# Local attention layers of a Trainium2 kernel: row maxima subtracted on GpSimd, and a new order of the x transposes, the gates and Gelu

## The chip, the cores and the metric

The kernel runs on one core of one Trainium2 chip. The metric is the device time of one execution in microseconds. The engines are PE (TensorE, matmuls and transposes), DVE (VectorE), ACT (ScalarE), POOL (GpSimd) and SP (which issues most DMAs).

## The reference

The program computes eight blocks on x of 16 sequences x 256 tokens x 128 channels. The change touches one of them, `_L2_ffn_ref`: six layers, each a local attention and a gated feed-forward, both with a residual.

```python
def local_attention(q, k, v):              # window 32, looks at its own and the window before
    sim = jnp.einsum('bhwie,bhwje->bhwij', bq, bk2) * QK_SCALE
    sim = jnp.where(mask, -jnp.finfo(sim.dtype).max, sim)
    attn = jax.nn.softmax(sim, -1)
    out = jnp.einsum('bhwij,bhwje->bhwie', attn, bv2)
def attn_layer(x, Wqkv, qs, ksc, Wo):      # 16 heads of 64
    q = l2norm(q) * qs; k = l2norm(k) * ksc
    q = q * cos * scale + rotate_half(q) * sin * scale
    k = k * cos * inv + rotate_half(k) * sin * inv
    out = local_attention(q, k, v)
    return out @ Wo
def ffn_layer(x, g, bln, W1, b1, W2, b2):
    xn = (x - mu) / jnp.sqrt(var + 1e-05) * g + bln
    a, gate = jnp.split(xn @ W1 + b1, 2, -1)
    return a * jax.nn.gelu(gate, approximate=False) @ W2 + b2
for i in range(6):
    x = attn_layer(shift_tokens(x), ...) + x
    x = ffn_layer(shift_tokens(x), ...) + x
```

## The kernel before

The whole network is one program of stages. The stage `local_layers` (L782) runs the six layers as 6 x 16 = 96 passes g, one sequence per pass, 95 of them in a hardware loop on each engine and the last written out behind it. There is no scheduler: each engine has its own instruction stream, written by hand in `start`, `iteration` and `finish`, and semaphores tie the streams together. A pass works at several sequences at once: the attention of sequence g, the projections of the next one, and the feed-forward of earlier ones.

A pass has two halves, o = 0 and o = 1, for heads 0 to 7 and 8 to 15; h = 2g + o. In both halves PE runs, in this order:

- `project_rows` (L1007): two projections of x to q and k rows, into two PSUM banks; `scores` (L1037): 128 small matmuls; `project_rows` again, each of which needs the bank back from ACT's square and DVE's sine product;
- `project_v` (L1013), four matmuls; in the first half then `output` (L1076) and `give` (L1112), the output and down projections; in the second `gates` (L1093, L1098, the gate projection);
- `turn_probs` (L1049), 8 transposes of the probabilities, and `turn_qk` (L1023), 16 transposes of rotated q and k;
- in the first half `turn_normed` (L1086), in the second `ups` (L1093, L1098, the up projection);
- `weigh` (L1063): 128 small matmuls, probabilities by v;
- only at the end of the pass, `turn_x` (L998): two transposes of the staged rows of sequence g + 2 into PSUM bank 7 (`f_p`), which gates, ups and turn_normed use too.

ACT takes results out of PSUM: `square` (L1188, for the norms of q and k), `move_v` (L1192), `exps` (L1204, the exponents in place in `probs`), `move_probs` (L1209), `move_qk` (L1198), `move_normed` (L1221), `move_heads` (L1214), `open_gates` (L1227, L1231: three Gelus into `gate`), `move_x` (L1180, L1181: two copies, bank 7 to `x`). Gelu is in another table set than Exp and needs an ACT_TABLE_LOAD; so does the first square of a pass.

DVE rotates (L1286 by cosine, L1290 by sine), sums squares (L1295), runs Newton steps for the norms (L1304 to L1311), and does the softmax in `shift_scores`: per half and e = 0, 1 a mask addition out of PSUM (L1319), the row maximum (L1323) and the subtraction of it (L1325), then in `invert_sums` the sum (L1331) and the reciprocal (L1333). `hide_rows` (L1363) multiplies gates and up projection.

POOL adds the two products of the rotation (`add_sin`, L932), multiplies by the norms (L939) and multiplies the exponents by the inverse sums (`weight`, L946); it also copies the windows of x (L959).

PE's `project_rows` of the next pass waits for `x_moved`, that is for ACT's two copies of x. Each engine runs its stream strictly in order; a wait stops all that stands behind it.

Of the kernel before, what the change touches and what calls it, by code (L numbers as in the profile page):

```python
# [27 lines left out]
ALU = mybir.AluOpType  # L28
# [753 lines left out]
def local_layers(core, name, t, y, base, w, fw, gains):  # L782
# [29 lines left out]
    with ExitStack() as ctx:  # L812
# [20 lines left out]
        eps, rstd = sb("eps", [P, 2]), sb("rstd", [P, 2])  # L833
        normed_rows, normed_t = sb("normed_rows", [P, 2, D]), sb("normed_t", [P, SEQ])
        gate, hidden = sb("gate", [P, 3, SEQ]), sb("hidden", [P, 3, SEQ])
        rows_p, t_p, s_p = core.banks[0:2], core.banks[2:4], core.banks[4:6]
# [11 lines left out]
        def f_fill(g):  # L848

            return 4 * g + 2 if not isinstance(g, int) or g <= LAST else 4 * LAST + 2 + 3 * (g - LAST)  # L850

        def rows_of(b):
# [14 lines left out]
        with nc.Block() as block:  # L867
# [60 lines left out]
            def _(pool):  # L928
# [5 lines left out]
                def norm(u, s):  # L934
                    pool.wait_ge(newton, 11 * (u + 1))
                    for n in range(4):
# [3 lines left out]
                            .then_inc(rot_ready, 1)  # L940

                def weight(h):
                    for e in range(2):
                        pool.wait_ge(inverse_ready, 2 * h + e + 1)
                        mine = probs[e][:].rearrange("p (n k) -> p n k", k=HD)
                        nc.gpsimd.tensor_tensor(mine, mine, along(inverse[:, e, :], HD), ALU.mult).then_inc(probs_ready, 1)  # L946
# [23 lines left out]
                def iteration(g, last=False):  # L970
                    for o in range(2):
                        h = 2 * g + o
                        if not last:
                            add_sin(h + 2, o, 0)
                        weight(h)
                        if o == 0:
                            deviations(g)
                        if not last:
                            add_sin(h + 2, o, 1)
                            if o == 0:  # L980
                                for bank in range(2):
                                    pool.wait_ge(t_filled[bank], 20 * g + 12)
                                copy_window(g + 1)
                            norm(h + 2, o)
# [8 lines left out]
            def _(pe):  # L993
# [85 lines left out]
                def turn_normed(g):  # L1079
                    pe.wait_ge(normed, g + 1)  # L1080
                    if isinstance(g, int) and g > LAST:
                        pe.wait_ge(f_freed, 3 * g)
                    else:
                        pe.wait_ge(x_moved, g + 2)
                    for i in range(2):
                        last = nc.tensor.transpose(f_p[:, tile_of(i)], normed_rows[:, i, :], core.ident[:])  # L1086
                    last.then_inc(f_filled, 1)

                def hide(g, n, at):

                    pe.wait_ge(f_freed, 3 * g + n)
                    for c in range(2):
# [7 lines left out]
                def gates(g):  # L1100
                    pe.wait_ge(fw_loaded, ((g + NB - 2) >> 4) * DMA + DMA)
                    hide(g, 1, 0)

# [26 lines left out]
                def iteration(g, last=False):  # L1130
                    for o in range(2):
# [11 lines left out]
                        if o == 0:  # L1143
                            project_v(1, fill, g >> 4)
                            output(g)
                            give(g)
                        elif more:
                            pe.wait_ge(window_ready, g + 2)
                            project_v(0, fill, (g + 1) >> 4)
                        if o == 1:  # L1150
                            gates(g)
# [3 lines left out]
                        if o == 0:  # L1155
                            turn_normed(g)
                        else:
                            ups(g)
                        weigh(h, o, turned)
                    if not last:  # L1160
                        turn_x(g + 2, 3 * g + 3)

# [12 lines left out]
            def _(act):  # L1175
# [48 lines left out]
                def open_gates(g):  # L1224
                    act.wait_ge(f_filled, f_fill(g) + 2)
                    for c in range(2):
# [19 lines left out]
                def iteration(g, last=False):  # L1246
                    for o in range(2):
# [12 lines left out]
                        if more:  # L1260
                            move_v(1 - o, 3, fill)
                        if o == 1:
                            open_gates(g)
                        move_probs(fill + 2 if more else fill)
                        if more:
                            move_qk(1 - o, fill + 3)
                        if o == 0:
                            move_normed(g)
                        move_heads(h, o)
                    if not last:  # L1270
                        move_x(g + 2, f_fill(g) + 3)

# [8 lines left out]
            def _(dve):  # L1281
# [34 lines left out]
                def shift_scores(h, e):  # L1316
# [6 lines left out]
                    nc.vector.tensor_reduce(best[:, e, :], by_head(probs[e]), AX, ALU.max).then_inc(max_ready, 1)  # L1323
                    dve.wait_ge(max_ready, unit)
                    nc.vector.tensor_tensor(by_head(probs[e]), by_head(probs[e]), along(best[:, e, :], HD), ALU.subtract)\  # L1325
                        .then_inc(shifted, 1)

# [28 lines left out]
                def hide_rows(g):  # L1356

                    dve.wait_ge(f_filled, f_fill(g) + 3)
                    for c in range(3):
# [29 lines left out]
                def start():  # L1389
# [10 lines left out]
                    dve.sem_inc(ffn_added, NB)  # L1400
                    dve.sem_inc(g_freed, 1)
                    dve.sem_inc(w_loaded, DMA)
                    dve.sem_inc(fw_loaded, DMA)
# [1079 lines left out]
```

## Time and profile before

| | before |
|---|---|
| median of 3 runs | 7447.41 us (7445.93 to 7449.09) |
| the profiled execution | 7455.9 us |
| its span | 7454.2 us |
| PE busy | 6733.5 us (90%) |
| DVE busy | 5166.1 us (69%) |
| ACT busy | 4157.2 us (56%) |
| POOL busy | 2490.2 us (33%) |
| mean granted clock of PE | 0.94 |
| local layers | about 2243 to 6540 us of the span |

The span runs from the first to the last instruction of the profile; the execution's own time lies a little over it. The granted clock is the share of full speed that TensorE was allowed: 1.00 is 2.4 GHz, 0.50 is 1.2 GHz. "Idle before" an instruction is the time its engine waited, with the instruction that released it behind the arrow. Instructions of one engine overlap a little, so a start is a better mark than an end.

### The profile page before, as it was taken

How to read it: one execution, taken by the hardware profiler on the slowest of the kernel's cores; microseconds unless marked ns; L12 is line 12 of the kernel's file. 1: busy time of each engine (PE TensorE's matmuls, PEld its weight loads, DVE VectorE, ACT ScalarE, POOL GpSimd, SP SyncE). 2: the span in 40 equal slices, each digit the busy share in tenths (PEclk: the TensorE clock that was granted, in tenths of full speed). 3: DMA queues.
4: the chain of work that ended last, by engine and by line, in shares of the span. 5: the costliest groups of instructions: out<-in, count | busy, mean ns of one | idle time of the engine just before them, and what ended most of it. 6: DMA issues, size and time to landing. Idle time of an engine off the chain costs nothing. (4 is left out here: it accounts for less than half of the span.)

```text
span 7454.2 us, 217712 instructions
## 1 busy us (share of the span) xinstructions
PE 6733.5 (90%) x79314; PEld 4586.7 (62%) x79314; DVE 5166.1 (69%) x14566; ACT 4157.2 (56%) x9934; POOL 2490.2 (33%) x2527
## 2 busy tenths in 40 slices
PE   7999979999988888888888888888888888869998
PEld 5777657776655555555555555555555555557666
DVE  4555445555657777777877777778777777758378
ACT  4666637774235555555555555555555555536455
POOL 0000010000005555555555555555555555430030
PEclk9999979999989999999999999999999999979989
DMA  1000000000010000000000000000000000010210
GB/s 33 24 25 24 29 22 29 27 28 19 9 42 27 4 4 4 22 4 4 4 22 5 4 4 22 4 5 4 22 4 4 23 4 4 5 35 16 73 43 24
DMA packets 131939, 133.17 MB, mean 18 GB/s; under 512 B 40302, under 2 KB 121982, under 8 KB 130814
## 3 DMA queue, kind: packets, MB, share of 16 engines
q1 hardware_dynamic: 115454, 103.45, 4.3%
q0 software_dynamic: 7936, 24.28, 1.1%
q10 hardware_dynamic: 8448, 4.20, 0.2%
q8 instruction: 51, 0.84, 0.0%
q14 instruction: 50, 0.41, 0.0%
HBM read 55.48 MB, written 10.49 MB: 9 GB/s over the span
## 5 line engine op out<-in xcount | busy, mean ns | idle before, releaser
L932 POOL TENSOR_TENSOR l_rot<-l_rot,l_by_sin 128x512 f32<-128x512 f32 x768 | 961.1, 1272 | 586.8 <-DVE l_by_sin L1290 578.5
L1007 PE MATMUL bank<-w_w,l_x 128*128 (+1 forms) x1536 | 892.0, 692 | 218.4 <-ACT l_x L1181 202.8
L1286 DVE TENSOR_TENSOR l_rot<-bank,l_cos 128x512 f32<-128x512 f32 x768 | 520.1, 677 | 687.8 <-ACT l_squares L1188 687.5
L939 POOL TENSOR_TENSOR l_rot<-l_rot,l_norms 128x512 f32<-128x512 f32 x768 | 798.7, 1070 | 485.5 <-DVE l_norms L1311 485.5
L1188 ACT ACTIVATE l_squares<-bank 128x512 f32<-128x512 f32 x768 | 447.6, 596 | 518.7 <-DVE l_square_sums L1295 491.3
L1013 PE MATMUL bank<-w_w,l_x_windows 128*128 (+1 forms) x1536 | 721.0, 602 | 0.0
L946 POOL TENSOR_TENSOR l_probs<-l_probs,l_inverse 128x512 f32<-128x512 f32 x384 | 392.2, 1042 | 893.0 <-DVE l_inverse L1333 893.0
L486 PE MATMUL bank<-a_qk 64*128 64x256 f32 (+2 forms) x2660 | 680.1, 381 | 6.1 <-DVE a_qk L668 3.5
L1023 PE MATMUL bank<-ident,l_rot 128*128 128x128 f32 x3072 | 550.0, 327 | 93.0 <-ACT l_probs_t L1209 75.3
L1007 PEld LDWEIGHTS bank<-w_w,l_x 128*128 128x128 f32 x1536 | 257.0, 196 | 528.1 <-issue 522.9
L593 ACT ACTIVATE a_probs_t<-bank 128x512 f32<-128x512 f32 (+1 forms) x656 | 355.9, 554 | 354.1 <-PE bank L494 354.1
L1023 PEld LDWEIGHTS bank<-ident,l_rot 128*128 128x128 f32 x3072 | 399.8, 165 | 240.0 <-ACT l_probs_t L1209 120.0
L1198 ACT ACTIVATE l_qk<-bank 128x512 f32<-128x512 f32 x768 | 452.3, 597 | 153.3 <-PE bank L1023 149.8
L402 POOL DMA_DIRECT2D a_w<-in_a x23 | 13.1, 568 | 1555.2 <-PE bank L514 1432.0
L1013 PEld LDWEIGHTS bank<-w_w,l_x_windows 128*128 128x128 f32 x1536 | 260.0, 189 | 429.1 <-issue 429.0
L1290 DVE TENSOR_TENSOR l_by_sin<-bank,l_sin 128x512 f32<-128x512 f32 x768 | 523.0, 681 | 0.9 <-POOL l_rot L932 0.9
L1192 ACT ACTIVATE l_v<-bank 128x512 f32<-128x512 f32 x768 | 454.9, 592 | 102.9 <-PE bank L1013 102.9
L486 PEld LDWEIGHTS bank<-a_qk 64*128 64x128 f32 (+1 forms) x2660 | 411.0, 188 | 135.3 <-issue 91.8
L1295 DVE TENSOR_REDUCE l_square_sums<-l_squares 128x8 f32<-128x512 f32 x768 | 487.3, 676 | 0.0
L716 DVE TENSOR_REDUCE a_neg_max<-bank 128x1 f32<-128x256 f32 x780 | 295.0, 420 | 270.5 <-PE bank L486 262.3
L1214 ACT ACTIVATE l_heads_t<-bank 128x512 f32<-128x512 f32 x384 | 208.4, 595 | 392.4 <-PE bank L1063 392.4
L1037 PEld LDWEIGHTS bank<-l_qk 64*32 64x32 f32 x24576 | 292.0, 120 | 215.6 <-issue 215.6
(264 smaller groups left out, 14459.2 us busy)
## 6 DMA issues: line engine op xcount, KB each, us to landing
a_x<-normed_t SPq DMA_DIRECT2D x320, 128.0 KB, 2.0
l_stage_rows<-inner SPq DMA_DIRECT2D x98, 128.0 KB, 2.1
w_w<-in_w SPq DMA_DIRECT2D x6, 2048.0 KB, 9.6
l_shifted_half<-inner SPq DMA_DIRECT2D x98, 63.5 KB
f_w<-in_f SPq DMA_DIRECT2D x9, 514.5 KB
a_w<-in_a POOLq DMA_DIRECT2D x18, 256.0 KB, 2.9
f_w<-in_f POOLq DMA_DIRECT2D x9, 512.0 KB
c_x<-normed_t SPq DMA_DIRECT2D x36, 128.0 KB, 2.0
```

The costliest lines, as they stand in the source:

```text
L486: last = nc.tensor.matmul(bank[:, t * SEQ + k0:t * SEQ + k1], queries, qk[p % 2][rows_of_head, keys_at + k0:keys_at + k1], start=True, sto ...
L932: nc.gpsimd.tensor_tensor(rot[s][n][:], rot[s][n][:], by_sin[n % 2][:], ALU.add).then_inc(summed, 1)
L939: nc.gpsimd.tensor_tensor(mine, mine, along(norms[s][:, 8 * n:8 * n + 8], HD), ALU.mult)\
L1007: nc.tensor.matmul(rows_p[i][:], x[:, W + i * P:W + (i + 1) * P], layer_w(layer, quad * QUAD, QUAD), start=True, stop=True).then_inc(rows_ ...
L1013: nc.tensor.matmul(t_p[j % 2][:], x_windows[:, j].rearrange("p t s c -> p (t s c)"), layer_w(layer, wv_at + o * QUAD, QUAD), start=True, s ...
L1023: last = nc.tensor.transpose(t_p[i][:, tile_of(n)], rot[s][2 * a + i][:, tile_of(n)], core.ident[:])
L1188: nc.scalar.activation(squares[i][:], rows_p[i][:], ACT.Square).then_inc(squared, 1)
L1192: nc.scalar.activation(v[:, j, o * QUAD:(o + 1) * QUAD], t_p[j % 2][:], ACT.Copy).then_inc(t_freed[j % 2], 1)
L1198: nc.scalar.activation(qk[o][:, :, 2 * a:2 * a + 2, W + i * P:W + (i + 1) * P], t_p[i][:].rearrange("p (n h s) -> p n h s", n=2, h=2), ACT ...
L1286: nc.vector.tensor_tensor(rot[s][2 * a + i][:], rows_p[i][:], cos[:, i, :], ALU.mult)
L1290: nc.vector.tensor_tensor(dst, src[:, :, ::-1, :], table, ALU.mult).then_inc(sin_done, 1)
L1295: nc.vector.tensor_reduce(square_sums[:, 8 * n:8 * n + 8], squares[i][:].rearrange("p (h d) -> p h d", d=HD), AX, ALU.add)\
```

## The change

The change has four parts, all in `local_layers`.

1. The subtraction of the row maxima moves from DVE (`shift_scores`) to POOL (`subtract_best`, between the first two sine additions and `weight`). ACT's exponents wait for POOL's `shifted`.
2. The x transposes of sequence g + 2 move on PE from the end of the pass to behind `project_v` of the second half, ACT's `move_x` to behind the last v copy of that half. `gates` now waits for the x copies, since both use bank 7.
3. On ACT `open_gates` moves from ahead of `move_probs` to behind `move_qk` in the second half; on PE `ups` moves behind `weigh`.
4. ACT runs a Square of one column into a new tile `warm` behind the Gelus, ahead of `move_heads`.

The semaphore counts of bank 7 follow: `f_freed` starts at one, and `hidden_fill` gives the count behind which gates and ups lie.

```diff
+        def hidden_fill(g):
+            return f_fill(g) + (2 if not isinstance(g, int) or g < LAST else 1)
...
+                def subtract_best(h):
+                    for e in range(2):
+                        pool.wait_ge(max_ready, 2 * h + e + 1)
+                        mine = probs[e][:].rearrange("p (n k) -> p n k", k=HD)
+                        nc.gpsimd.tensor_tensor(mine, mine, along(best[:, e, :], HD), ALU.subtract).then_inc(shifted, 1)
...
                             add_sin(h + 2, o, 0)
+                        subtract_best(h)
                         weight(h)
...
                 def turn_normed(g):
                     pe.wait_ge(normed, g + 1)
-                    if isinstance(g, int) and g > LAST:
-                        pe.wait_ge(f_freed, 3 * g)
-                    else:
-                        pe.wait_ge(x_moved, g + 2)
+                    pe.wait_ge(f_freed, 3 * g + 1)
...
-                    pe.wait_ge(f_freed, 3 * g + n)
+                    pe.wait_ge(f_freed, 3 * g + n + 1)
...
                 def gates(g):
                     pe.wait_ge(fw_loaded, ((g + NB - 2) >> 4) * DMA + DMA)
+                    if not isinstance(g, int) or g < LAST:
+                        pe.wait_ge(x_moved, g + 3)
                     hide(g, 1, 0)
...
                             project_v(0, fill, (g + 1) >> 4)
+                            turn_x(g + 2, 3 * g + 2)
                         if o == 1:
                             gates(g)
                         turn_probs(h, turned)
...
                         if o == 0:
                             turn_normed(g)
-                        else:
+                        weigh(h, o, turned)
+                        if o == 1:
                             ups(g)
-                        weigh(h, o, turned)
-                    if not last:
-                        turn_x(g + 2, 3 * g + 3)
...
                             move_v(1 - o, 3, fill)
-                        if o == 1:
-                            open_gates(g)
+                        if o == 1 and not last:
+                            move_x(g + 2, f_fill(g) + 1)
                         move_probs(fill + 2 if more else fill)
                         if more:
                             move_qk(1 - o, fill + 3)
                         if o == 0:
                             move_normed(g)
+                        else:
+                            open_gates(g)
+                            nc.scalar.activation(warm[:], core.ones[:, 0:1], ACT.Square)
                         move_heads(h, o)
-                    if not last:
-                        move_x(g + 2, f_fill(g) + 3)
...
                     nc.vector.tensor_reduce(best[:, e, :], by_head(probs[e]), AX, ALU.max).then_inc(max_ready, 1)
-                    dve.wait_ge(max_ready, unit)
-                    nc.vector.tensor_tensor(by_head(probs[e]), by_head(probs[e]), along(best[:, e, :], HD), ALU.subtract)\
-                        .then_inc(shifted, 1)
...
+                    dve.sem_inc(f_freed, 1)
```

In the new order, line numbers are those of the changed kernel. PE, the second half of a pass in the loop, before (L1013 is `project_v`, L1093 and L1098 first the gates and then the ups, L1049 and L1023 the transposes of probabilities and of q and k, L1063 `weigh`, L998 the x transposes):

```order
L1023 MATMUL bank<-ident,l_rot_3 128x128 x4
L1091 REGISTER_ALU
L1093 MATMUL bank<-l_normed_t,w_f 128x256 x2
L1098 MATMUL bank<-l_normed_t,w_f 128x256
L1063 MATMUL bank<-l_probs_t,l_v 64x32 x64
L995 ISA
L842 REGISTER_ALU
L998 MATMUL bank<-ident,l_stage_rows 128x128 x2
L862 REGISTER_ALU
L862 COMPARE_AND_BRANCH
```

And the same engine with the change, first behind `project_v`, then at the end of the pass (L1010 is the x transposes, L1102 and L1107 gates and ups, L1061, L1035 and L1075 as above):

```order
L1025 MATMUL bank<-w_w,l_x_windows 128x512 x2
L1007 ISA
L843 REGISTER_ALU
L1010 MATMUL bank<-ident,l_stage_rows 128x128 x2
L1110 ISA
L1102 MATMUL bank<-l_normed_t,w_f 128x256 x2
L1105 REGISTER_ALU
L1107 MATMUL bank<-l_normed_t,w_f 128x256
```

```order
L1035 MATMUL bank<-ident,l_rot_3 128x128 x4
L1075 MATMUL bank<-l_probs_t,l_v 64x32 x64
L1100 REGISTER_ALU
L1102 MATMUL bank<-l_normed_t,w_f 128x256 x2
L1107 MATMUL bank<-l_normed_t,w_f 128x256
L867 REGISTER_ALU
L867 COMPARE_AND_BRANCH
```

The x transposes now stand between the v projection and the gates, and the ups are the last matmuls ahead of the branch.

ACT with the change, the end of the second half (L1208 is `move_qk`, L1237 and L1241 the Gelus, L1281 the warm Square, L1224 `move_heads`):

```order
L1208 ACTIVATE l_qk<-bank 128x2x2x128 x2
L1235 REGISTER_ALU
L1237 ACT_TABLE_LOAD
L1237 ACTIVATE l_gate<-bank,w_f 128x256 x2
L1240 ISA
L1241 ACTIVATE l_gate<-bank,w_f 128x256
L1281 ACTIVATE l_warm<-ones 128x1
L1222 ISA
L1224 ACTIVATE l_heads_t<-bank 128x4x128 x2
L867 REGISTER_ALU
L867 COMPARE_AND_BRANCH
```

And the first rows of the loop on ACT with the change (L1198 is `square`):

```order
L867 ISA
L843 REGISTER_ALU
L1198 ACT_TABLE_LOAD
L1198 ACTIVATE l_squares<-bank 128x512
L1196 REGISTER_ALU
```

The Gelus stand behind the q and k copies. No table load stands ahead of the warm Square; the one at the first square of the loop is there as it was before.

POOL with the change, second half (L937 is `add_sin`, L951 the subtraction, L957 `weight`):

```order
L937 TENSOR_TENSOR l_rot_1<-l_rot_1,l_by_sin 128x512
L949 ISA
L951 TENSOR_TENSOR l_probs<-l_probs,l_best 128x512
L949 REGISTER_ALU
L951 TENSOR_TENSOR l_probs<-l_probs,l_best 128x512
L957 TENSOR_TENSOR l_probs<-l_probs,l_inverse 128x512 x2
```

The two subtractions, which stood on DVE behind each maximum, stand on POOL behind two sine additions and ahead of the multiplications by the inverse.

## Rows read from the trace of the kernel before

**Rows 1.** Windows: the loop of the local layers, every engine (busy us, instructions; PEclk, DMA share, GB/s).
```profile
core 0: us, PE busy (x) PEld busy (x) DVE busy (x) ACT busy (x) POOL busy (x), PEclk, DMA share, GB/s
2280.56:6453.72 4173.16, 3728.31 (x61290) 2432.88 (x61289) 3249.69 (x7720) 2359.45 (x4136) 2244.58 (x2256) 0.94 0.03 9
```
**Rows 2.** Timeline of PE: output matmuls of the first and the 95th pass.
```profile
2280.56 3.73 PE L1076 MATMUL bank<-w_w,l_heads_t 128*128 x32
...
6453.72 3.73 PE L1076 MATMUL bank<-w_w,l_heads_t 128*128 x32
```
**Rows 3.** Timeline of PE: one pass, and the start of the one before.
```profile
4457.18 3.73 PE L1076 MATMUL bank<-w_w,l_heads_t 128*128 x32
...
4501.99 3.73 PE L1076 MATMUL bank<-w_w,l_heads_t 128*128 x32
...
4512.95 1.98 PE L1007 MATMUL bank<-w_w,l_x 128*128 x4
4514.86 1.48 PE L1037 MATMUL bank<-l_qk 64*32 64x64 f32 x128
...
4521.98 1.03 PE L1093 MATMUL bank<-l_normed_t,w_f 128*128 128x256 f32 x4
...
4524.67 0.65 PE L1049 MATMUL bank<-ident,l_probs 128*128 128x128 f32 x4 [1.23 <-POOL l_probs L946]
4525.60 0.66 PE L1049 MATMUL bank<-ident,l_probs 128*128 128x128 f32 x4 [0.28 <-POOL l_probs L946]
4526.79 2.61 PE L1023 MATMUL bank<-ident,l_rot 128*128 128x128 f32 x16 [0.54 <-ACT l_probs_t L1209]
4529.24 1.03 PE L1093 MATMUL bank<-l_normed_t,w_f 128*128 128x256 f32 x4
...
4530.63 2.07 PE L1063 MATMUL bank<-l_probs_t,l_v 64*64 64x32 f32 x128
4532.63 0.44 PE L998 MATMUL bank<-ident,l_stage_rows 128*128 128x128 f32 x2
4535.19 2.77 PE L1007 MATMUL bank<-w_w,l_x 128*128 x4 [2.12 <-ACT l_x L1181]
...
4539.88 2.18 PE L1007 MATMUL bank<-w_w,l_x 128*128 x4
...
4545.49 3.73 PE L1076 MATMUL bank<-w_w,l_heads_t 128*128 x32
```
**Rows 4.** Windows of PE: two stretches (us, busy, PEclk, DMA share, GB/s).
```profile
4536.20:4539.60 3.40, 3.40 (x129) 0.51 0.00 0
4481.60:4485.00 3.40, 3.02 (x14) 0.50 0.00 0
```
**Rows 5.** Timeline of DVE: softmax of the second half, rotation of the next pass.
```profile
4519.12 0.69 DVE L1323 TENSOR_REDUCE l_best<-l_probs 128x8 f32<-128x512 f32 x1
4519.85 0.69 DVE L1325 TENSOR_TENSOR l_probs<-l_probs,l_best 128x512 f32<-128x512 f32 x1
...
4524.01 0.20 DVE L1333 RECIPROCAL l_inverse<-l_sums 128x8 f32<-128x8 f32 x1
...
4538.33 0.69 DVE L1286 TENSOR_TENSOR l_rot<-bank,l_cos 128x512 f32<-128x512 f32 x1 [6.63 <-ACT l_squares L1188]
```
**Rows 6.** Timeline of ACT: from the second exponent to the squares of the next pass.
```profile
4522.62 0.63 ACT L1204 ACTIVATE l_probs<-l_probs 128x512 f32<-128x512 f32 x1 [0.70 <-DVE l_probs L1325]
...
4523.75 1.28 ACT L1227 ACT_TABLE_LOAD   x1
4525.05 0.84 ACT L1227 ACTIVATE l_gate<-bank,w_f 128x256 f32<-128x256 f32 x2
...
4528.82 1.21 ACT L1198 ACTIVATE l_qk<-bank 128x512 f32<-128x512 f32 x2 [0.20 <-PE bank L1023]
...
4534.19 0.38 ACT L1181 ACTIVATE l_x<-bank 64x255 f32<-64x255 f32 x1
4536.41 1.28 ACT L1188 ACT_TABLE_LOAD   x1 [1.84 <-PE bank L1007]
```
**Rows 7.** Groups by line in the loop, POOL (count | busy us, mean ns | idle before).
```profile
L932 POOL TENSOR_TENSOR l_rot<-l_rot,l_by_sin 128x512 f32<-128x512 f32 x752 | 941.1, 1272 | 582.9 <-DVE l_by_sin L1290 574.7
...
L946 POOL TENSOR_TENSOR l_probs<-l_probs,l_inverse 128x512 f32<-128x512 f32 x376 | 384.0, 1042 | 860.9 <-DVE l_inverse L1333 860.9
```

More of the change, by code:

```diff
@@ L834, in local_layers @@
         normed_rows, normed_t = sb("normed_rows", [P, 2, D]), sb("normed_t", [P, SEQ])
+        warm = sb("warm", [P, 1])
         gate, hidden = sb("gate", [P, 3, SEQ]), sb("hidden", [P, 3, SEQ])
@@ L1224, in open_gates @@
                 def open_gates(g):
-                    act.wait_ge(f_filled, f_fill(g) + 2)
+                    act.wait_ge(f_filled, hidden_fill(g) + 1)
                     for c in range(2):
@@ L1356, in hide_rows @@
                 def hide_rows(g):
-                    dve.wait_ge(f_filled, f_fill(g) + 3)
+                    dve.wait_ge(f_filled, hidden_fill(g) + 2)
                     for c in range(3):
```

## The prediction

> **What bounds the kernel now.** I read the windows of the stage first, for the busy share of each engine; then PE's timeline, for its waits and their releasers; then the granted clock in short stretches; then the timelines of DVE, ACT and POOL, for the chain behind each wait. The change touches only the local layers. From the start of PE's output matmuls of one pass at 2280.56 us to those of the 95th at 6453.72 us there are 94 passes of the loop over g, 44.40 us each; PE is busy in 3728.31 of these 4173.16 us, and every other engine in less [rows 1, 2]. The program runs 95 passes of this loop, so a microsecond per pass is 95 us. PE is the bound: to shorten a pass is to remove PE's waits or to give it its clock.
>
> One pass on PE starts at 4501.99 and ends at 4545.49, 43.50 us; the one before it, begun at 4457.18, took 44.81 us [rows 3]. Its waits: 1.23, 0.28 and 0.54 us around the transposes of the probabilities in the second half (o = 1), and 2.12 us at the end, where PE's first projection of the next pass needs ACT's copy of x [rows 3]. The rest of the pass PE works nearly without a gap.
>
> The clock is the second cost. From 4536.2 us, just behind the 2.12 us wait, PE was granted 0.51 for 3.40 us, which is the 1.2 GHz level; the projection there took 2.77 us. In the pass before, a second such stretch lay behind the waits for the probabilities: 0.50 from 4481.6 to 4485.0 us [rows 3, 4]. A pass with one slow stretch takes 43.50, one with two 44.81, so **a slow stretch costs 1.3 us**, and the mean of 44.40 says that the second comes in two passes of three.
>
> **The subtraction on POOL.** Per half, two DVE subtractions of 0.69 us go, two POOL ones come. No row shows POOL subtracting, but its multiplication by the inverse has the same tile, in place, with the same broadcast operand: 1042 ns [rows 7]. I take that; its longest sibling with a full second operand (l_rot plus l_by_sin) has 1272 ns [rows 7] and is the upper end, DVE's 0.69 the lower. Against the old trace of the second half: maximum 0 ends at 4519.81, POOL subtracts from 4519.89 to 4520.93; DVE no longer subtracts between the maxima (a step of 0.61 us), so maximum 1 ends at 4521.13, and POOL's second subtraction runs from 4521.21 to 4522.25. The exponent that started at 4522.62 starts at 4522.31 [rows 5, 6]. So the move is a small gain although POOL is slower, because the second maximum comes earlier. DVE then waits twice for an exponent (0.5 and 0.4 us), so its saved 2.7 us per pass shrink to some 0.3 us per half at the second reciprocal, 4524.01 before [rows 5]. POOL has room: ahead of the subtraction its two sine additions end some 0.7 us before maximum 0 is there, and its multiplications start by 4522.7 at the soonest, behind the subtraction.
> The Trainium skill (GPSIMD Engine Reference, Engine selection) puts elementwise work on a tile on VectorE, since GpSimd takes about twice as long with two inputs. By that a subtraction would take some 1.4 us; the row of 1042 ns for the same form decides here, and the rule is a rival below.
>
> **The second half on PE**, counted from its first projection at 4512.95 us (W). The x transposes move from the end to behind the v projection: at W+9.03 (gates began at 4521.98) to W+9.47. The gates then wait for ACT's x copies, which now stand behind the second exponent (W+9.36) and the last v copy. From that exponent to the end of its v copy (where the table load began, 4523.75) were 1.13 us, and the two x copies take some 0.38 each [rows 3, 6], so x is there at W+11.25 and **PE waits about 1.8 us here**. Gates 1.45 us (4521.98 to the start of the 1.23 us wait) end at W+12.75; the probabilities are ready by then (the second ones by W+12.3, for they came 2.9 us behind the exponent before), so their three waits are gone. From turn_probs to the q and k transposes 1.3 us (4524.67 to 4526.79 less 0.28 and 0.54), those 2.45 us, heads (weigh) 2.0 us: W+18.5. Meanwhile ACT ends its q and k copies 3.24 us after PE began those transposes (4526.79 to 4530.03), at W+17.3, loads Gelu's table (1.28) and runs two Gelus (0.84), both to W+19.43; the up projection, now last, waits for them: **a new wait of 1.0 us**. Up projection 1.39 us (4529.24 to 4530.63): the next pass begins at W+20.9, against 4535.19, W+22.24 [rows 3, 6]. That is **1.34 us less**.
> The same skill (ScalarE: Activation LUTs, What ACT_TABLE_LOAD costs) adds a drain of about 1.38 us to each switch. Here the Gelu begins 1.30 us after the load began, at 4525.05 [rows 6], so nothing is added; by the page the new wait would be 2.4 us.
>
> **The start of the next pass.** x is ready, so the 2.12 us wait and its slow stretch go. But the warm Square does not bring the table back: the order shows a table load ahead of the first squares (L1198) in the loop as before and none before the warm one. This load still waits for PE's first projection (it began at 4536.41, 1.22 us behind the start; I take 1.15 with the clock up), and DVE's rotation starts 1.92 us after the load began, at 4538.33 [rows 5, 6]; its first sine product is there two DVE steps later, some 1.3 us, so the second projections can start 4.4 us after the first, against 4.69 before, at 4539.88 [rows 3]. So the fast clock on the projection and scores is worth only **0.3 us** here: with the clock up, projection and scores are done 3.4 us after the start, as in the second half (4512.95 to 4516.34) [rows 3], and PE then waits some 1.0 us for DVE. ACT's warm Square costs about 0.2 us in front of the head copies; the scores behind them have over 1 us of cover. The rest of the first half is PE's work in a row and stays.
>
> **The sum.** 43.50 - 1.34 - 0.30 = 41.86 us, and 0.1 us for PE's issue at the loop's branch, where no wait hides it any more: 41.96 us with no slow stretch. I expect slow stretches in few passes: the 1.8 us wait is shorter than the 2.12 us that always had one, and the v projection and the gates beside it are dense matmuls. One in eight passes adds 0.16: 42.12. Against 44.40 that is 2.28 us by 95 passes, 217 us. The profiled execution took 7455.9 us (span 7454.2), so 7239; the median of the runs shown is 8.5 us lower: **7230 us**.
>
> **Rivals.**
> 1. The clock still falls behind the 1.8 us wait in half to all passes. For it: waits of 1.23, 0.28 and 0.54 us, 2.05 in sum, had it in two of three passes. It adds 0.65 to 1.3 us: 42.6 to 43.3 us per pass, 7276 to 7343 us.
> 2. POOL's subtraction takes 1.4 us, by the rule above, or is held up by DVE's reads. The second exponent comes 0.7 us later and the wait for x is 2.5 us, more than the 2.12 us that had a slow stretch each time: 41.96 + 0.7 + 1.3 = 43.96 us, 7406 us. Against it: the row of 1042 ns.
> 3. **Slower**: PE's stops are only spread out. The clock falls twice per pass, behind the wait for x and behind the new wait for Gelu, which follows the heads' small matmuls. 41.96 + 2.6 = 44.56 us, 15 us more: 7462 us; a third stretch at the wait for DVE gives 7586. It decides once two stretches come in every pass. Against it: those heads and the scores alone never had a slow stretch in the first half, and 1.0 us is half of 2.12.
> 4. The drain of the page is real behind the q and k copies: both switches cost 1.38 more, 44.7 us, 7476 us. Both loads in the trace speak against it.
> 5. The warm Square has the table back in time after all, that is, it doesn't do what the order shows: the wait of 1.0 us for DVE goes, 41.12 us, 7135 us.
>
> **How the numbers follow.** Forecast 0.55, rival 1 0.27, rival 2 0.06, rival 3 0.06, rival 4 0.02, rival 5 0.04. With POOL at 1272 ns the forecast gives 7275 us, with 0.69 no less than 7165, for the 0.7 us earlier exponent shortens the wait for x alone. The range 7180 to 7345 takes in the forecast with its sizes and rival 1, over 8 in 10. A measurement here tells about 0.2% (15 us) from no change. Faster is all but rivals 3 and 4, less a bit: 0.91; within 0.2% 0.03; slower 0.06.
>
> **What would show it.** In the profile of after: a pass of 42.0 us on PE; POOL's subtraction at 1.04 us; an idle of 1.8 us before the gates released by ACT's x copy, none before turn_probs, 1.0 us before the up projection released by Gelu, 1.0 us before the second projections released by the sine product; ACT's load at the first squares still waiting for the projection; a mean granted clock near 0.99 in the stage, from 0.94. A mean of 0.96 or less says rival 1, 0.94 rival 3. A wait of over 2.2 us before the gates would break the step on the second exponent.

## The result

| | before | changed |
|---|---|---|
| median | 7446.67 us (7445.31 to 7449.09, 4 runs) | 7241.44 us (7236.89 to 7247.50, 4 runs) |
| the profiled execution | 7455.9 us | 7247.5 us |
| its span | 7454.2 us | 7245.8 us |
| mean granted clock of PE | 0.941 | 0.977 |

The ratio is 0.9725, interval [0.9708, 0.9741]: 205 us faster. The time and its direction were right, 7230 us predicted. One term of the sum was wrong and was cancelled by an allowance next to it.

The profile after, the same windows as [rows 1], PE alone (us, busy, PEclk, DMA share, GB/s), from the first to the 95th pass:

```profile
2281.06:6243.37 3962.31, 3514.34 (x61289) 1.00 0.03 10
```

94 passes in 3962.31 us are 42.15 us each, against 44.40, and the clock is at 1.00, against 0.94. Over these 94 passes the stage gains 210.9 us; the changed kernel is half a microsecond longer ahead of them and 2.0 us longer behind them, which leaves the 208.4 us between the profiled executions.

One pass on PE, the lines that answer to [rows 3]:

```profile
4516.19 3.73 PE L1088 MATMUL bank<-w_w,l_heads_t 128*128 x32
...
4527.15 1.98 PE L1019 MATMUL bank<-w_w,l_x 128*128 x4
...
4536.18 0.38 PE L1010 MATMUL bank<-ident,l_stage_rows 128*128 128x128 f32 x2
4538.35 1.10 PE L1102 MATMUL bank<-l_normed_t,w_f 128*128 128x256 f32 x4 [1.79 <-issue]
...
4539.72 1.04 PE L1061 MATMUL bank<-ident,l_probs 128*128 128x128 f32 x8
...
4546.46 1.13 PE L1102 MATMUL bank<-l_normed_t,w_f 128*128 128x256 f32 x4 [0.84 <-ACT l_gate L1237]
...
4548.01 1.98 PE L1019 MATMUL bank<-w_w,l_x 128*128 x4
...
4552.70 2.18 PE L1019 MATMUL bank<-w_w,l_x 128*128 x4 [1.30 <-DVE l_by_sin L1301]
...
4558.31 1.95 PE L1088 MATMUL bank<-w_w,l_heads_t 128*128 x16
```

The 2.12 us at the end of a pass and the three waits around the probabilities are gone. In their place stand 1.79 us for ACT's x copies (the row says "issue", since PE's sequencer held the wait; the second x copy ends at 4538.25, 0.10 us before the gates start, and e7 below removes the wait by moving these copies), 0.84 us for Gelu and 1.30 us for DVE. The second half, from its first projection to the next pass, takes 20.86 us (4527.15 to 4548.01), where it took 22.24. From there to the second projections it is 4.69 us, exactly as in the pass of [rows 3].

ACT in the same pass, against [rows 6]; then DVE and POOL, against [rows 5, 7]:

```profile
4536.48 0.63 ACT L1214 ACTIVATE l_probs<-l_probs 128x512 f32<-128x512 f32 x1 [0.20 <-POOL l_probs L951]
...
4537.87 0.38 ACT L1191 ACTIVATE l_x<-bank 64x255 f32<-64x255 f32 x1
...
4544.28 1.28 ACT L1237 ACT_TABLE_LOAD   x1
4545.57 0.84 ACT L1237 ACTIVATE l_gate<-bank,w_f 128x256 f32<-128x256 f32 x2
...
4546.65 0.21 ACT L1281 ACTIVATE l_warm<-ones 128x1 f32<-128x1 f32 x1
...
4549.23 1.28 ACT L1198 ACT_TABLE_LOAD   x1 [1.40 <-PE bank L1019]
```

```profile
4534.64 0.69 DVE L1334 TENSOR_REDUCE l_best<-l_probs 128x8 f32<-128x512 f32 x1
4535.83 0.69 DVE L1339 TENSOR_REDUCE l_sums<-l_probs 128x8 f32<-128x512 f32 x1 [0.50 <-ACT l_probs L1214]
...
4551.77 0.68 DVE L1301 TENSOR_TENSOR l_by_sin<-bank,l_sin 128x512 f32<-128x512 f32 x1
```

```profile
4535.41 1.04 POOL L951 TENSOR_TENSOR l_probs<-l_probs,l_best 128x512 f32<-128x512 f32 x1 [0.28 <-DVE l_best L1334]
```

```profile
L951 POOL TENSOR_TENSOR l_probs<-l_probs,l_best 128x512 f32<-128x512 f32 x384 | 400.2, 1042 | 282.4 <-DVE l_best L1334 282.4
```

POOL's subtraction takes 1042 ns, as its multiplication did. The second exponent starts 9.33 us behind the half's first projection (it was 9.67). The load at the first square still waits for PE's projection, and begins 1.22 us behind its start, as it did in the pass of [rows 6], where the clock fell only 1.0 us behind that start.

### The profile page after: what moved, and what is told of

Its sections match the earlier page's. It is cut to its first block and busy times, and to the rows that moved or that the text cites. A ratio compares the mean times of both kernels' runs of the same rounds, so it can differ in the third digit from the quotient of the medians.

```text
span 7245.8 us, 217809 instructions
## 1 busy us (share of the span) xinstructions
PE 6522.4 (90%) x79314; PEld 4468.9 (62%) x79314; DVE 4927.7 (68%) x14182; ACT 4182.4 (58%) x10030; POOL 2901.3 (40%) x2911
## 5 line engine op out<-in xcount | busy, mean ns | idle before, releaser
L937 POOL TENSOR_TENSOR l_rot<-l_rot,l_by_sin 128x512 f32<-128x512 f32 x768 | 961.1, 1272 | 438.6 <-DVE l_by_sin L1301 424.5
L1019 PE MATMUL bank<-w_w,l_x 128*128 (+1 forms) x1536 | 802.0, 631 | 133.8 <-DVE l_by_sin L1301 126.3
L1198 ACT ACTIVATE l_squares<-bank 128x512 f32<-128x512 f32 x768 | 447.5, 596 | 518.9 <-DVE l_square_sums L1306 491.8
L1219 ACT ACTIVATE l_probs_t<-bank 128x512 f32<-128x512 f32 x384 | 208.7, 595 | 598.2 <-PE bank L1061 598.2
L1035 PE MATMUL bank<-ident,l_rot 128*128 128x128 f32 x3072 | 476.4, 283 | 74.3 <-ACT l_probs_t L1219 48.0
L951 POOL TENSOR_TENSOR l_probs<-l_probs,l_best 128x512 f32<-128x512 f32 x384 | 400.2, 1042 | 282.4 <-DVE l_best L1334 282.4
L1208 ACT ACTIVATE l_qk<-bank 128x512 f32<-128x512 f32 x768 | 450.0, 597 | 90.5 <-PE bank L1035 87.2
L1035 PEld LDWEIGHTS bank<-ident,l_rot 128*128 128x128 f32 x3072 | 322.2, 140 | 229.4 <-ACT l_probs_t L1219 92.7
L957 POOL TENSOR_TENSOR l_probs<-l_probs,l_inverse 128x512 f32<-128x512 f32 x384 | 400.2, 1042 | 126.6 <-DVE l_inverse L1341 126.5
```

The source lines that it names most:

```text
L937: nc.gpsimd.tensor_tensor(rot[s][n][:], rot[s][n][:], by_sin[n % 2][:], ALU.add).then_inc(summed, 1)
L1019: nc.tensor.matmul(rows_p[i][:], x[:, W + i * P:W + (i + 1) * P], layer_w(layer, quad * QUAD, QUAD), start=True, stop=True).then_inc(rows_ ...
L1035: last = nc.tensor.transpose(t_p[i][:, tile_of(n)], rot[s][2 * a + i][:, tile_of(n)], core.ident[:])
L1198: nc.scalar.activation(squares[i][:], rows_p[i][:], ACT.Square).then_inc(squared, 1)
L1208: nc.scalar.activation(qk[o][:, :, 2 * a:2 * a + 2, W + i * P:W + (i + 1) * P], t_p[i][:].rearrange("p (n h s) -> p n h s", n=2, h=2), ACT ...
```

## The experiments

The theory: the second half got shorter because PE waits for a shorter ACT queue (x behind the second exponent, Gelu behind the q and k copies), POOL's subtraction makes that exponent earlier, and the clock stays up because the wait for x is short enough. The rivals: one part alone is the gain and the rest rides along; the subtraction is hidden; the new waits are set by something else than the rows name. Ten kernels, each beside runs of the kernel before on the same chip (medians 7448.47, 7449.21 and 7452.91 us for the three sets).

| kernel | median us | ratio to before, interval | us per pass without a fall |
|---|---|---|---|
| changed | 7241.44 | 0.9725 [0.9708, 0.9741] | 42.11 |
| e1, DVE subtracts | 7368.39 | 0.9889 [0.9873, 0.9906] | 42.41 |
| e2, part 1 alone | 7417.49 | 0.9956 [0.9939, 0.9972] | 43.16 |
| e3, part 3 alone | 7451.52 | 1.0005 [0.9995, 1.0014] | 44.25 |
| e4, part 2 alone | 7304.36 | 0.9804 [0.9787, 0.9820] | 42.29 |
| e5, no warm Square | 7237.80 | 0.9714 [0.9697, 0.9731] | 42.08 |
| e6, Exp in the warm one | 7129.54 | 0.9569 [0.9552, 0.9586] | 40.85 |
| e7, x ahead of v | 7160.15 | 0.9611 [0.9593, 0.9628] | 41.23 |
| e8, e6 and e7 | 7048.94 | 0.9463 [0.9446, 0.9480] | 39.96 |
| e9, Gelu's table ahead | 7140.15 | 0.9581 [0.9565, 0.9597] | 40.96 |
| e10, all three | 6952.47 | 0.9328 [0.9312, 0.9344] | 38.78 |

A "fall" is a stretch of some 3.4 us at the 1.2 GHz level. The last column is the distance between the output matmuls of two passes in which the windows show none, away from the changes of layer. The kernel before has no such pass: its 43.50 us hold one fall, which comes some 1.0 us or more behind the start of the first projection and costs nothing there, as e2 shows. Falls per pass, and means over passes, are counted over the 89 passes from the fourth on.

### e1: the subtraction back on DVE

```diff
+                    dve.wait_ge(max_ready, unit)
+                    nc.vector.tensor_tensor(by_head(probs[e]), by_head(probs[e]), along(best[:, e, :], HD), ALU.subtract)\
+                        .then_inc(shifted, 1)
...
-                        subtract_best(h)
```

> The changed kernel with the subtraction back on DVE (part 1 undone). Theory (the second exponent sets the wait for x): the exponent comes 0.31 us later, PE waits 2.1 us for x instead of 1.79, a pass is 42.42 us, 7270 us, if the clock stays up. Since 2.12 us had a slow stretch in every pass of the kernel before, I expect stretches again, 1.3 us each: 43.7 us per pass, 7390 us. Rival (POOL's subtraction is worth nothing, its wait is hidden by the gates): 7241 us.

Measured: 7368.39 us, 127 more than the changed kernel. PE's timeline, two passes of this kernel at the gates, then the clock behind each:

```profile
4174.66 1.10 PE L1095 MATMUL bank<-l_normed_t,w_f 128*128 128x256 f32 x4 [2.12 <-issue]
4175.60 0.59 PE L1100 MATMUL bank<-l_normed_t,w_f 128*128 128x256 f32 x2
...
4217.08 1.54 PE L1095 MATMUL bank<-l_normed_t,w_f 128*128 128x256 f32 x4 [2.13 <-issue]
4218.42 1.06 PE L1100 MATMUL bank<-l_normed_t,w_f 128*128 128x256 f32 x2
```

```profile
4174.60:4177.30 2.70, 2.41 (x14) 1.00 0.00 0
4217.00:4220.40 3.40, 3.32 (x12) 0.59 0.00 0
```

The wait is 2.12 us, 0.33 more than with POOL's subtraction, and a pass without a fall takes 42.41, as expected. Behind the same wait one pass keeps the clock and the next loses it: a fall came in 63 of 89 passes (0.71 per pass, mean 43.45 us), not in all, so the time lies between the two numbers of the expectation. The direct part is 0.3 us by 95 passes, 29 us; the other 98 us are the clock. The rival falls.

### e2, e3, e4: the parts alone

> The kernel before with only the subtraction moved to POOL (part 1 alone). Theory: the probabilities come some 0.3 to 0.5 us earlier, the wait for x and its slow stretch stay. If the second slow stretch stays in two of three passes, 44.1 us per pass, 7417 us; if the shorter waits end it, 43.2 us, 7333 us. Rival (POOL is slower per operation, so the chain is longer): 7447 us or more.

```diff
-                    nc.vector.tensor_tensor(by_head(probs[e]), by_head(probs[e]), along(best[:, e, :], HD), ALU.subtract)\
-                        .then_inc(shifted, 1)
...
+                        subtract_best(h)
                         weight(h)
```

Measured: 7417.49 us, the first number, though by another way: a pass without a fall takes 43.16 us, and there are 1.16 falls per pass (1.69 before), with a mean pass of 43.99. Those behind the waits for the probabilities came in 20 of 94 passes, against 64 before; those at the start stayed, but came earlier and cost more. POOL's longer operation is a small gain by itself: 31 us. PE's timeline of this kernel at two starts of a pass, the first with the clock up, the second with a fall in the middle of the wait:

```profile
4383.10 1.98 PE L1014 MATMUL bank<-w_w,l_x 128*128 x4 [2.12 <-ACT l_x L1188]
...
4387.79 2.18 PE L1014 MATMUL bank<-w_w,l_x 128*128 x4 [1.30 <-DVE l_by_sin L1297]
```

```profile
4426.26 3.41 PE L1014 MATMUL bank<-w_w,l_x 128*128 x4 [2.12 <-ACT l_x L1188]
...
4431.90 2.18 PE L1014 MATMUL bank<-w_w,l_x 128*128 x4 [0.81 <-DVE l_by_sin L1297]
```

From first to second projections these take 4.69 and 5.64 us. So what a fall costs there depends on when it comes: nothing in the pass of [rows 3], where it came 1.0 us behind the start of the first projection, 0.95 us when it comes ahead of that start. The kernel before has values between, among them the pass that began at 4457.18, the other one of [rows 3]:

```profile
4481.98 3.52 PE L1023 MATMUL bank<-ident,l_rot 128*128 128x128 f32 x16 [0.54 <-ACT l_probs_t L1209]
...
4491.28 3.23 PE L1007 MATMUL bank<-w_w,l_x 128*128 x4 [2.12 <-ACT l_x L1181]
...
4496.38 2.18 PE L1007 MATMUL bank<-w_w,l_x 128*128 x4 [0.18 <-issue]
```

Its fall at the start came 0.6 us behind that of the projection, and first to second projections took 5.10 us.

> The kernel before with only Gelu behind the q and k copies and the ups behind the heads (part 3 alone). Theory: the x transposes stand behind the ups in the same bank and must wait for DVE's hidden products, so PE's wait at the end grows by more than the 0.54 us that move_probs gains: 43.8 us per pass without a second slow stretch, 45.1 with, 7410 to 7515 us. Rival (the late Gelu is the gain by itself): under 7350 us.

```diff
-                        if o == 1:
-                            open_gates(g)
                         move_probs(fill + 2 if more else fill)
...
                             move_normed(g)
+                        else:
+                            open_gates(g)
                         move_heads(h, o)
...
-                        else:
-                            ups(g)
                         weigh(h, o, turned)
+                        if o == 1:
+                            ups(g)
```

Measured: 7451.52 us; the interval contains 1. PE's timeline of this kernel, the end of the second half and the next start:

```profile
4265.21 1.13 PE L1093 MATMUL bank<-l_normed_t,w_f 128*128 128x256 f32 x4 [0.84 <-ACT l_gate L1227]
...
4267.31 0.44 PE L998 MATMUL bank<-ident,l_stage_rows 128*128 128x128 f32 x2 [0.54 <-DVE l_hidden L1363]
4269.24 1.98 PE L1007 MATMUL bank<-w_w,l_x 128*128 x4 [1.49 <-ACT l_x L1181]
...
4273.93 2.18 PE L1007 MATMUL bank<-w_w,l_x 128*128 x4 [1.30 <-DVE l_by_sin L1290]
```

As expected the x transposes now wait for DVE's hidden products (0.54 us), and the pass is longer, 44.25 us instead of 43.50, also more than the 43.8 expected; the ups now wait 0.84 us for Gelu. But there are only 0.13 falls per pass, against 1.69, which the expectation did not have, and that pays it back: the same time by two opposite effects, and inside the expected range by luck. The wait in front of the projection is split in two, 0.54 and 1.49 us. In front of the probabilities' transposes PE waits 1.23 and 0.27 us as before, and yet the falls behind them are gone too; which of the new waits does that was not tried. The second projections start 4.69 us after the first here too, with the clock up.

> The kernel before with only the early x transposes (part 2 alone; Gelu between the x copies and move_probs, ups ahead of the heads, DVE subtracts, no warm Square). Theory: the wait for x (2.1 us) delays the gates, these Gelu, and move_probs stands behind Gelu, so PE waits some 2.4 us more before the q and k transposes: about 43.3 us per pass with a fast clock, 44.6 with one slow stretch, 7340 to 7470 us. Rival (the wait for x at the end was all that mattered): 42.1 us, under 7260 us.

```diff
                             project_v(0, fill, (g + 1) >> 4)
+                            turn_x(g + 2, 3 * g + 2)
...
+                        if o == 1 and not last:
+                            move_x(g + 2, f_fill(g) + 1)
                         if o == 1:
                             open_gates(g)
...
-                    if not last:
-                        turn_x(g + 2, 3 * g + 3)
```

Measured: 7304.36 us, 144 less than before and less than the expected range; the pass without a fall is 42.29 us, not 43.3. ACT's and PE's timelines of this kernel:

```profile
4148.15 0.38 ACT L1184 ACTIVATE l_x<-bank 64x255 f32<-64x255 f32 x1
4148.54 1.28 ACT L1230 ACT_TABLE_LOAD   x1
4149.84 0.84 ACT L1230 ACTIVATE l_gate<-bank,w_f 128x256 f32<-128x256 f32 x2
```

```profile
4148.62 1.10 PE L1095 MATMUL bank<-l_normed_t,w_f 128*128 128x256 f32 x4 [2.13 <-issue]
...
4151.58 2.61 PE L1028 MATMUL bank<-ident,l_rot 128*128 128x128 f32 x16 [0.55 <-ACT l_probs_t L1212]
```

PE began these gates only at 4148.62. I had the load wait for them; it does not, it runs beside them, and the Gelus follow at once, so PE waits 0.55 us before the q and k transposes and not 2.4 us. The early x is the largest part, though not all: it leaves 63 us. Some 50 of these are the clock: falls cost it 0.53 us per pass (mean 42.82, without a fall 42.29), and the changed kernel has next to none. e1, which has parts 2, 3 and 4, still falls in 63 of 89 passes, so it is the subtraction on POOL that ends the falls.

Alone the three parts give 31, -3 and 144 us, 172 in sum; together 205. The missing 33 us are not the clock. A pass loses 0.88 us to falls before, 0.83 in e2, 0.12 in e3, 0.53 in e4 and 0.02 with the change, so here the savings of the parts, 0.05, 0.76 and 0.35 us, sum to more than the 0.86 saved together. They lie in the waits. Without falls part 1 takes 0.34 us off a pass, part 3 adds 0.75 and part 2 takes off 1.21, 0.80 in sum, and together they take off 1.39. The likely reason is that part 3 alone leaves the x transposes behind the ups in one bank (the 0.54 us in e3's rows), where they no longer stand with the early x.

Part 3 is not shown to gain anything. On top of part 2 it costs: e1 takes 7368 us and e4 7304, and the warm Square, which e1 has too, costs only 0.03 us per pass (e5). The kernel with parts 1 and 2 and without part 3 was not run. As an estimate, e4's 42.29 us less the 0.30 that POOL's subtraction gave from e1 to the changed kernel are 41.99 us per pass, no more than the 42.11 with part 3, if the clock stays up there.

### e5 and e6: what the warm activation does

```diff
-                            nc.scalar.activation(warm[:], core.ones[:, 0:1], ACT.Square)
```

> The changed kernel without the warm Square (part 4 undone). Theory (it is off the path: no table load goes with it): same, 7241 us within 5. Rival (it brings the table back in time): slower by up to 1.2 us per pass, 7355 us.

Measured: 7237.80 us, within the runs of the changed kernel, and a pass of 42.08 us instead of 42.11. Part 4 gains nothing.

```diff
-                            nc.scalar.activation(warm[:], core.ones[:, 0:1], ACT.Square)
+                            nc.scalar.activation(warm[:], core.ones[:, 0:1], ACT.Exp)
```

> The changed kernel with Exp in place of Square in the warm activation (its result is not used): the order then has the table load in front of it, ahead of the head copies, and none at the first square. Theory (the load behind PE's first projection sets the rotation and so PE's wait of 1.30 us in front of the second projections): the rotation starts 1.3 us earlier, the wait goes, 40.9 us per pass, 7127 us. Rival (the head copies come 1.3 us later and hold up the scores, or something else sets the second projections): 7200 to 7241 us.

Measured: 7129.54 us against 7127. ACT's and PE's timelines of this kernel:

```profile
4077.96 1.28 ACT L1281 ACT_TABLE_LOAD   x1
4079.25 0.20 ACT L1281 ACTIVATE l_warm<-ones 128x1 f32<-128x1 f32 x1
4079.36 1.07 ACT L1224 ACTIVATE l_heads_t<-bank 128x512 f32<-128x512 f32 x2
4080.42 0.60 ACT L1198 ACTIVATE l_squares<-bank 128x512 f32<-128x512 f32 x1
```

```profile
4079.18 1.98 PE L1019 MATMUL bank<-w_w,l_x 128*128 x4
4081.09 1.48 PE L1049 MATMUL bank<-l_qk 64*32 64x64 f32 x128
4082.59 2.18 PE L1019 MATMUL bank<-w_w,l_x 128*128 x4
```

The load has moved into ACT's free time, the first square comes 1.24 us behind the projection's start instead of 2.52, and PE's 1.30 us wait is gone: 42.11 to 40.85 us. So the load in front of the first square set the start of the pass in the changed kernel. For the kernel before this is read from its trace and not tried: in all its 94 passes the second projections start 3.47 to 3.52 us behind that load, whenever the load starts (1.22 to 1.68 us behind the first projections); in the changed kernel it is 3.47 us, away from the changes of layer.

### e7 and e8: x ahead of the v copies

```diff
-                            project_v(0, fill, (g + 1) >> 4)
                             turn_x(g + 2, 3 * g + 2)
+                            project_v(0, fill, (g + 1) >> 4)
...
                             square(h + 2, 1)
+                        if o == 1 and not last:
+                            move_x(g + 2, f_fill(g) + 1)
                         if more:
                             move_v(1 - o, 0, fill)
```

> The changed kernel with the x transposes ahead of the v projection and ACT's x copies behind the squares, ahead of the v copies. Theory (PE's wait of 1.79 us is the exponents in front of the x copies in ACT's queue): it goes, and some 0.5 us come in front of the second turn_probs, which waits for POOL: 40.9 us per pass, 7122 us. Rival (the v copies come later and hold up project_v and the exponents by the 0.75 us of the x copies, and the chain of the probabilities moves with them): 41.7 us, 7200 us.

Measured: 7160.15 us. PE's timeline of this kernel:

```profile
4120.56 1.03 PE L1102 MATMUL bank<-l_normed_t,w_f 128*128 128x256 f32 x4
...
4123.22 0.66 PE L1061 MATMUL bank<-ident,l_probs 128*128 128x128 f32 x4 [0.55 <-POOL l_probs L957]
...
4124.65 1.06 PE L1035 MATMUL bank<-ident,l_rot 128*128 128x128 f32 x8 [0.34 <-ACT l_probs_t L1219]
4126.06 0.63 PE L1035 MATMUL bank<-ident,l_rot 128*128 128x128 f32 x4 [0.34 <-ACT l_qk L1208]
```

The 1.79 us are gone and the 0.55 us for POOL came, as expected; two waits of 0.34 us for ACT's copies, where there was one of 0.25 and which I had not counted, make most of the difference between 40.9 and 41.23 us.

> e6 and e7 together. Theory (two separate waits): 39.7 us per pass, 7008 us. Rival (DVE or POOL becomes the bound of the pass): 40.5 us or more, 7085 us or more.

Measured: 7048.94 us, 39.96 us per pass. From e7's 41.23 this is e6's gain once more (1.27 us): the two waits are separate. It lies above the number for two separate waits by what e7 missed, and below the rival's 7085.

### e9 and e10: Gelu's table ahead

```diff
+                        if o == 1:
+                            nc.scalar.activation(warm_gelu[:], core.ones[:, 0:1], ACT.Gelu)
                         move_probs(fill + 2 if more else fill)
```

> The changed kernel with one more one-column activation, a Gelu behind ACT's x copies and ahead of move_probs in the second half, where ACT waits 2.11 us for PE. The table load goes with it. Theory (PE's wait of 0.84 us in front of the ups is the 1.28 us of the load behind the q and k copies): the wait goes, 41.3 us per pass, 7161 us. Rival (the load and the small Gelu, 1.5 us, push move_probs back, or the ups wait for something else): 7241 us or more.

Measured: 7140.15 us, 40.96 us per pass, 0.3 less than expected. PE's timeline of this kernel:

```profile
4119.28 1.13 PE L1103 MATMUL bank<-l_normed_t,w_f 128*128 128x256 f32 x4
4120.25 0.59 PE L1108 MATMUL bank<-l_normed_t,w_f 128*128 128x256 f32 x2
4120.68 1.88 PE L1020 MATMUL bank<-w_w,l_x 128*128 x4
```

No wait stands in front of the ups. `weigh` to ups takes 2.00 us instead of 2.91, ups to the next pass 1.40 instead of 1.55, and from there to the second projections it is 4.59 instead of 4.69: 1.16 us in sum, of which only 0.84 stood in the rows as a wait.

> e8 (Exp in the warm activation, x copies ahead of the v copies) with the small Gelu of e9. ACT's wait in front of move_probs is only 1.13 us there, so some 0.35 us of load and Gelu lie on the path to the q and k transposes. Theory: 39.96 - 0.84 + 0.2 to 0.35 = 39.3 to 39.5 us per pass, 6990 to 7005 us. Rival (DVE, busy nearly all of the pass by then, becomes the bound): no faster than 7049 us.

Measured: 6952.47 us, ratio 0.9328 [0.9312, 0.9344], 38.78 us per pass: faster than either number of the expectation. The small Gelu did not delay the q and k transposes: the first copy of the probabilities started 0.97 us behind its transposes instead of 0.69 in e7, but the second transposes wait for POOL anyway. DVE is not the bound: it still waits 0.93 and 0.73 us for ACT's squares in each pass. This version beats both kernels: it is 500 us faster than the kernel before in its own set of runs, where the change gave 205.

## Why the prediction was right

**What bounds the kernel**: right. Removing PE's waits and falls moved the time nearly by as much as they moved the pass: 1.26 us by 95 passes in e6 are 120 us, and 112 were measured, since the passes at the changes of layer gain less.

**The subtraction on POOL**: right in each number: 1042 ns taken, 1042 measured; the exponent 0.31 us earlier, 0.34 measured; DVE's waits for the exponents 0.5 and 0.4, measured 0.50 and 0.40. Too small was its weight: I gave it 0.3 us per pass through the wait for x and did not work out what the wait would be without it. e1 did: 2.12 us, with falls in 63 of 89 passes. The limits that it gave, 7165 and 7275 us, and rival 2's 0.7 us count the changed length of a subtraction twice. By its own chain the second subtraction starts when the second maximum is there, and the row at 4535.41 shows POOL waiting for that, so the length counts once: some 0.35 us earlier with 0.69, 0.23 later with 1.27, 0.44 later with 1.4. The forecast itself uses 1042 ns and is not touched.

**The second half**: right. The wait for x was 1.79 (forecast 1.8), Gelu's 0.84 (1.0), the half 20.86 us (20.9). Two small errors in it cancel: Gelu's wait was forecast 0.16 us too long, and from the ups to the next pass it is 1.55 us behind such a wait, where 1.39 was taken.

**The start of the next pass**: this step failed. "So the fast clock on the projection and scores is worth only 0.3 us here" should have said nothing, against the pass of [rows 3] from which the sum starts: 4.69 us there and 4.69 after, and in e3 as well. In that pass the fall came too late to delay the load, which begins 1.22 us after the projection in both kernels, where I took 1.15. And PE follows the end of the sine product (4552.44) by a quarter of a microsecond, which I left out. So PE's wait for DVE is 1.30 us, not 1.0. From the same comes a second error: "a slow stretch costs 1.3 us" was the difference of two passes, not the price of each. The 1.31 us between 43.50 and 44.81 are 0.91 at the q and k transposes (3.52 us against 2.61) and 0.41 at the start of the next pass (5.10 against 4.69). In the 43.50 us pass the stretch at the start cost nothing, since the load, the squares and the rotation set the time there in any case; e2 shows 0.95 us where the fall comes earlier. The sum was not hurt, for it starts from a pass in which the fall was free and compares with the mean of all. That the 2.12 us wait "always had" a slow stretch is nearly so: it had one in 93 of 94 passes.

**The clock**: right in the main case. The allowance of 0.16 us for falls in one pass of eight was not needed, for the one fall, in the first pass, stayed the only one in the loop, nor was the 0.1 us for the branch (in e9, where no wait hides it, ups to next pass take 1.40 us against the 1.39 taken). Those 0.26 us stood against the missing 0.30: 42.12 forecast, 42.11 measured in nearly every pass. The sum was good partly by luck.

**The rivals**: 1 fell, for no fall came behind the 1.79 us wait in 89 passes, but it was near: 0.33 us more of wait, with the subtraction on DVE, brings falls in 63 of 89. Rival 3 fell: neither behind the wait for Gelu nor behind that for DVE did the clock fall. Rival 4, the drain of the Trainium skill (ScalarE: Activation LUTs, What ACT_TABLE_LOAD costs), fell: the Gelu starts 1.29 us behind the start of its load, and the load 0.02 us behind the end of the q and k copies. Rival 2 fell: the subtraction is 1.5 times as long as on DVE (1042 ns against 0.69 us), not twice. Rival 5 fell as stated, and e6 shows the 1.0 us it would have brought to be 1.26.

## What to carry to other kernels

Read where an ACT_TABLE_LOAD stands in the built program, not where a small activation is meant to put it: a function that lies in the active set, as the Square here, moves no load, one of the set to come does, and two such activations in ACT's free time were worth 1.26 and 1.15 us per pass here, some 110 and 100 us. An operation can move to an engine on which it is 1.5 times as long and still shorten the chain, if it frees the step behind it on the old engine. Price a change of waits by what it does to the granted clock as well: 0.3 us of wait were worth 29 us directly and 98 us through the clock. Take each part out of the finished change by itself: here part 3 never was, and beside part 2 it cost 64 us.

## What the runs showed of the hardware

- The same wait of PE loses the clock in one pass and not in another. A wait of 1.79 us between the x transposes and the gates: no fall in 89 passes; 2.12 us at the same place: in 63 of 89 (e1) and 48 of 89 (e4); 2.12 us between the x transposes and the projection: in 93 of 94 passes of the kernel before and in 88 of 94 of e2. Nor does the single wait decide it: behind 1.23 and 0.27 us at the probabilities the clock fell in 64 of 94 passes before and in none of e3, where the waits behind them differ. What decides it stays open. I had not expected a third of a microsecond to separate the first two.
- A table load may run ahead of the wait of its activation, or behind it. The Gelu's load began while its gates were not yet computed (e4), the load at the first square waited 1.40 us for PE. In the built program the first square needs two semaphores and the wait for PE stands on an instruction ahead of the load; the Gelu's one wait stands on the Gelu. That this placement is the cause was not tried by itself.
- A load costs 1.28 to 1.30 us in all, whatever follows it: Gelu, Square or Exp.
